# Heads of a graph attention stack: the weighted sum moved one step later in a 1-2-1-0 pattern, with W, projection, features and sides moved along

## The chip, the cores and the metric

One core of a Trainium2 chip. The metric is the device time of one execution in microseconds, the median of several runs. Engines are named as in the profile: PE (TensorE), DVE (VectorE), ACT (ScalarE), POOL (GpSimd), SP (SyncE, which here only loads and stores).

## The reference

Four graph layers, each followed by a residual and a layer norm, on x [16, 512, 64] and a 512 x 512 adjacency. The change is in the eight heads of the second:

```python
def gat_layer(x, graph, W, b):
    h = x @ W                                             # W [8 heads][64, 128]
    s = jnp.einsum('bnd,bmd->bnm', h, h) * graph
    s = jnp.where(s == 0.0, NEG_INF, s)
    a = jax.nn.softmax(s, axis=2)
    return jnp.einsum('bnm,bmd->bnd', a, h) + b
heads = jax.vmap(lambda W, b: gat_layer(flow_x, graph, W, b))(Wh, bh)
cat = jnp.moveaxis(heads, 0, 2).reshape(B, N, H * D)
x = jax.nn.leaky_relu(cat, negative_slope=0.01)
out = gat_layer(x, graph, W_out, b_out)                   # the outer attention
```

## The kernel before

Every engine has its own instruction list, written out by hand, and semaphores (`h_...`) tie them together. An engine takes its list strictly in order, so a wait holds back all that stands behind it.

The heads stage handles two heads at a time, a **pair** i (64 pairs, four to a batch), and each pair in four **steps** t = 0 to 3, one for each tile of 128 rows; g = 4i + t. Each engine runs a loop over g, and a job of an earlier pair is hung into certain steps. In PE's order in one step of the kernel before:
- the scores of tile t of both heads, six matmuls (L953 to L957), into banks 0 and 1, once DVE has reduced the step before;
- at t=3 **W** (L968): banks 6 and 7 from `pxn`, for pair i-2;
- the eight transposes (L752) of the exponentials of step g-2 into banks 2 and 3;
- at t=0 the **features** of pair i+1 (L934, L935) into bank 7;
- at t=1 the transposes of the **reciprocals** of the row sums, pair i-2, into bank 6 (L752, from `rcd`);
- once a batch, at t=2 (g % 16 = 10), the **sides**: x of the next batch transposed into bank 6 (L752, from `xd`); and at t=2 four steps on (g % 16 = 14) the **fold** product (L1002) into bank 6, from `gT2`;
- one of four parts of the **weighted sum** (L1012) into bank 4, first part at t=2, last at t=1 of the pair after;
- at t=1 the **projection** (L1022) of pair i-3 into bank 5.

ACT, in its step: copies of the transposed tiles (L671), at t=3 the bias on W's result (L680, `zz`), the two exponentials (L691), at t=0 `features_high` (L653, `hr`), at t=1 the copy of the reciprocals out of bank 6 (L700, `rcbc`), and once a batch `gT2` (L707), `side_high` (L648) and the copy into G (L716). DVE: two reductions (L1318) of the scores, at t=0 leaky ReLU on `zz` (L1323), at t=2 the multiply that makes `pxn` from bank 4 and `rcbc` (L1331), two passes that make the exponentials' input `ex` (L1337), at t=1 `features_low` (L1304, `hl`) and the reciprocal (L1347), once a batch `side_low` (L1299). POOL: three small operations that make the exponentials' bias `ng` (L458 to L463), at t=2 the reciprocals spread out into `rcd` (L436), and once a batch `stage_batch`.

The trace names tiles by their storage: `pxn` is z there, `zz` is hf, `rcbc` is hb, `wm_raw` is v_st_all, `gT2` is gT, and both halves of the sides are x_st_all.

Of the kernel before, what the change touches and what calls it, by code (L numbers as in the profile page):

```python
# [5 lines left out]
ALU = mybir.AluOpType  # L6
# [6 lines left out]
P = 128  # L13
# [13 lines left out]
HTAIL = 15  # L27
# [15 lines left out]
def gnn_stack_program(nc, x, adj, iv, W1, b1, W2, b2, Wh, bh, Wo, bo, W_l2, W_l3, a_l3, bias_l3, out):  # L43
    with ExitStack() as ctx:
# [302 lines left out]
        def _(pool):  # L347
# [91 lines left out]
            def heads_pool():  # L439
# [13 lines left out]
                for g in range(HSTEPS + HTAIL):  # L453
# [10 lines left out]
                    if t == 2 and 0 <= i - 1 < PAIRS:  # L464
                        copy_reciprocals(i - 1)
# [22 lines left out]
        def _(act):  # L488
# [155 lines left out]
            def heads_act():  # L644
# [16 lines left out]
                for g in range(HSTEPS + HTAIL):  # L661
# [32 lines left out]
                    if t == 0 and i + 1 < PAIRS:  # L694
                        features_high(i + 1)
                    if t == 1 and 0 <= i - 2 < PAIRS:
                        act.wait_ge(h_rcb_pe, i - 1)
                        if i - 2 >= 1:
                            act.wait_ge(h_pxn, i - 2)
                        act.copy(rcbc, banks[6][:, :]).then_inc(h_rcbc, 1)  # L700
                    if g % 16 == 10:
                        bg = (g - 26) // 16
                        if 0 <= bg < B:
                            act.wait_ge(h_G, 4 * bg + 4)
                            if bg >= 1:
                                act.wait_ge(h_gn_pe, bg)
                            act.copy(gT2[:, :], banks[5][:, :]).then_inc(h_gev, 1)  # L707
                        if g // 16 + 1 < B:
                            side_high(g // 16 + 1)
                    if g % 16 == 14:  # L710
                        bg = (g - 30) // 16
                        if 0 <= bg < B:
                            act.wait_ge(h_gn_pe, bg + 1)
                            if bg == 0:
                                act.wait_ge(s_normed, CHUNKS)
                            act.copy(G[:, bg * T * D:(bg + 1) * T * D], banks[6][:, 0:T * D]).then_inc(h_gn, 1)  # L716
# [33 lines left out]
        def _(pe):  # L750
# [170 lines left out]
            def heads_pe():  # L921
# [20 lines left out]
                for g in range(HSTEPS + HTAIL):  # L942
# [16 lines left out]
                    if t == 3 and 0 <= i - 2 < PAIRS:  # L959
                        iz = i - 2  # L960
                        pe.wait_ge(h_pxn, iz + 1)
                        pe.wait_ge(h_al, min(iz + 3, PAIRS))
                        pe.wait_ge(h_xl, min((g + 5) // 16 + 1, B))
                        if (g - 31) // 16 >= 0:
                            pe.wait_ge(h_gn, min((g - 31) // 16 + 1, B))
# [13 lines left out]
                    if t == 0 and i + 1 < PAIRS:  # L979
# [4 lines left out]
                    if t == 1 and 0 <= i - 2 < PAIRS:  # L984
                        ir = i - 2
                        pe.wait_ge(h_rcd, ir + 1)
                        if ir >= 1:
                            pe.wait_ge(h_z, 2 * ir)
# [419 lines left out]
```

## Time and profile before

| what | value |
|---|---|
| runs | 1720.88 us median of 3 (1712.52 to 1724.06) |
| profiled execution | 1721.86 us, span 1720.1 us |
| granted clock, mean | 0.925 |
| heads stage | 196 to 1238 us of the span |
| outer attention, third and last layer | 1262 to 1720 us |

The profiled execution lies 1 us above the median, and 1.8 us of it is outside the span. All times of the trace are counted from the start of the span.

### The profile page before, as it was taken

What the parts mean: (1) busy time and instruction counts of PE and PEld (TensorE: products, weight loads), DVE (VectorE), ACT (ScalarE), POOL (GpSimd) and SP (SyncE); (2) the same over time, 40 slices, a digit from 0 to 9 for tenths busy, and PEclk for the clock granted to TensorE, in tenths of its full rate; (3) what the DMA queues carried; (4) which work ended last, traced back from release to release, by engine and by line L of the source; (5) the groups of instructions that cost most, each with busy time, mean ns of one, the idle gap of its engine ahead of it and who ended that gap; (6) DMA issues with size and microseconds to landing.
All of it is one profiled execution on the core that took longest, in us unless ns stands there. A gap on an engine that the chain in (4) does not pass through costs nothing.

```text
span 1720.1 us, 28535 instructions
## 1 busy us (share of the span) xinstructions
PE 1511.6 (88%) x8508; PEld 932.9 (54%) x8508; DVE 1216.5 (71%) x2906; ACT 1114.4 (65%) x2449; POOL 570.4 (33%) x1130
## 2 busy tenths in 40 slices
PE   6999598998989989999899899899979995699992
PEld 5666344444544444444444444444447774578882
DVE  3343777777778777777777777777645888846676
ACT  3222477777777778777777777777745673467781
POOL 1100334344444344344334344444233551411010
PEclk9999699999999999999999999999966997868885
DMA  8000000000000000000000000000000000000002
GB/s 147 1 1 0 1 1 1 1 1 1 1 1 1 1 1 1 1 1 1 1 1 1 1 1 1 1 1 1 1 1 1 1 1 1 1 1 1 0 2 49
DMA packets 30731, 10.09 MB, mean 6 GB/s; under 512 B 29056, under 2 KB 30080, under 8 KB 30592
## 3 DMA queue, kind: packets, MB, share of 16 engines
q1 hardware_dynamic: 28608, 7.75, 2.4%
q8 instruction: 67, 1.10, 0.3%
q10 hardware_dynamic: 1984, 0.66, 0.2%
q14 instruction: 72, 0.59, 0.1%
HBM read 6.30 MB, written 2.10 MB: 5 GB/s over the span
## 4 chain that ended last, share of the span: by engine, by line
issue 36%; POOL 24%; PE 18%; DVE 6%; ACT 2%; POOLq 0%; DVEq 0%; ACTq 0%
POOL pb L458 7%; POOL pn L459 7%; PE bank L887 7%; PE bank L752 5%; POOL ng L463 5%; POOL rcd L436 4%; PE bank L858 2%; PE bank L857 1%; DVE X L1105 1%; PE bank L866 1%; PE bank L868 1%; DVE mean L1103 1%; DVE X L1124 1%; DVE vare L1110 1%; DVE v_st_all L1131 1%
## 5 line engine op out<-in xcount | busy, mean ns | idle before, releaser
L1318 DVE CUSTOM_DVE_ANT_0 sc<-bank,A 128x512 f32<-128x512 f32 x512 | 332.9, 688 | 204.7 <-PE bank L957 204.2
L691 ACT ACTIVATE pr<-ex,ng 128x512 f32<-128x512 f32 x512 | 366.8, 722 | 134.2 <-POOL ng L463 132.4
L752 PE MATMUL bank<-ident,pr 128*128 128x128 f32 x2560 | 382.0, 290 | 3.4 <-ACT pT_all L671 1.6
L752 PEld LDWEIGHTS bank<-ident,pr 128*128 128x128 f32 x2560 | 289.8, 147 | 155.5 <-issue 98.0
L671 ACT COPY pT_all<-bank 128x512 f32<-128x512 f32 x512 | 275.1, 592 | 119.2 <-PE bank L752 119.1
L1337 DVE SCALAR_TENSOR_TENSOR ex<-sc 128x512 f32<-128x512 f32 x512 | 331.8, 690 | 0.0
L458 POOL TENSOR_SCALAR pb<-mx 128x2 f32<-128x2 f32 x256 | 131.0, 512 | 590.4 <-DVE mx L1318 589.3
L1012 PE MATMUL bank<-pT_all,xd 128*64 128x512 f32 x1024 | 278.6, 621 | 44.1 <-DVE z L1331 42.9
L953 PEld LDWEIGHTS bank<-x_st_all,hr 64*128 64x128 f32 x512 | 48.3, 185 | 213.6 <-issue 205.3
L887 PE MATMUL bank<-hb,pT_all 128*128 128x64 f32 x1024 | 156.1, 307 | 0.4 <-ACT pT_all L604 0.4
L887 PEld LDWEIGHTS bank<-hb,pT_all 128*128 128x128 f32 x1024 | 153.9, 231 | 0.7 <-ACT pT_all L604 0.6
L459 POOL TENSOR_SCALAR pn<-mx 128x2 f32<-128x2 f32 x256 | 136.9, 535 | 0.0
L953 PE MATMUL bank<-x_st_all,hr 64*128 64x512 f32 x512 | 129.3, 501 | 5.7 <-DVE mx L1318 4.2
L390 POOL TENSOR_SCALAR ng<-mx 128x1 f32<-128x1 f32 x128 | 52.7, 412 | 236.6 <-DVE mx L1229 210.2
L604 ACT COPY pT_all<-bank 128x512 f32<-128x512 f32 x128 | 75.0, 586 | 58.3 <-PE bank L752 58.2
L1012 PEld LDWEIGHTS bank<-pT_all,xd 128*64 128x64 f32 x1024 | 52.4, 135 | 102.0 <-ACT pT_all L671 53.9
L463 POOL TENSOR_TENSOR ng<-pb,pn 128x2 f32<-128x2 f32 x256 | 96.0, 375 | 21.3
L955 PE MATMUL bank<-x_st_all,hl 64*128 64x512 f32 x512 | 102.1, 395 | 0.0
L957 PE MATMUL bank<-x_st_all,hr 64*128 64x512 f32 x512 | 101.9, 394 | 0.0
L968 PE MATMUL bank<-z,v_st_all 64*128 64x512 f32 x256 | 68.8, 611 | 37.1 <-DVE x_st_all L1299 29.9
L691 ACT ACTIVATION_READ_ACCUMULATOR pr<-ex,ng 128x1 f32 x512 | 99.4, 194 | 0.0
L1323 DVE SCALAR_TENSOR_TENSOR hf<-hf 128x512 f32<-128x512 f32 x128 | 82.5, 687 | 6.5 <-ACT hf L680 6.5
(168 smaller groups left out, 2274.8 us busy)
## 6 DMA issues: line engine op xcount, KB each, us to landing
G<-in_x_dram SPq DMA_DIRECT2D x4, 512.0 KB, 9.3
X<-in_x_dram SPq DMA_DIRECT2D x4, 512.0 KB, 6.8
out_dram<-X SPq DMA_DIRECT2D x16, 128.0 KB, 2.2
A<-in_adj_dram SPq DMA_DIRECT2D x4, 256.0 KB, 4.5
v_st_all<-in_L_gnn_Wh_dram ACTq DMA_DIRECT2D x4, 128.0 KB, 5.9
wo_all<-in_L_gnn_W_out_dram SPq DMA_DIRECT2D x1, 256.0 KB, 2.9
ex<-in_L_gnn_W_dram ACTq DMA_DIRECT2D x4, 32.0 KB, 7.5
bh_col<-in_L_gnn_bh_dram SPq DMA_DIRECT2D x8, 0.5 KB, 2.1
```

The source lines that it names most:

```text
L458: pool.tensor_scalar(pb[:, f, :], mx2[:, f, :], 0.0, GROW, ALU.is_equal, ALU.mult).then_inc(h_pb, 1)
L459: pool.tensor_scalar(pn[:, f, :], mx2[:, f, :], -GROW, None, ALU.mult).then_inc(h_pb, 1)
L463: pool.tensor_tensor(ng2[:, f, :], pb[:, f, :], pn[:, f, :], ALU.add).then_inc(h_ng, 1)
L671: act.copy(pT_all[:, iq % 2, h, :, tq * P:(tq + 1) * P], banks[2 + h][:, :].rearrange("p (m c) -> p m c", m=T)).then_inc(h_pt, 1)
L691: act.activation(pr[:, 2 * f + h, :], ex[:, 2 * f + h, :], ACT.Exp, bias=ng2[:, f, h:h + 1], scale=-GROW, accum_out=h_ls[:, i % 2, h, t:t ...
L752: return pe.transpose(to, of, ident[0:parts, 0:parts])
L887: mm = pe.matmul(banks[6 + slot][:, part * D:(part + 1) * D], pT[:, slot, m, part * P:(part + 1) * P], hb[:, slot, m, 0:D], start=(m == 0) ...
L953: pe.matmul(banks[h][:, :], hr[side[h], par, tile], xh[bp][side[h], :], start=True, stop=False)
L955: pe.matmul(banks[h][:, :], hl[side[h], par, tile], xh[bp][side[h], :], start=False, stop=False)
L1012: mm = pe.matmul(banks[4][h * D:(h + 1) * D, :], xd[:, ia // 4 % 2, m, 0, :], pT_all[:, ia % 2, h, m, :], start=(m == 0), stop=(m == T - 1))
L1318: dve.tensor_tensor_reduce(sc[:, 2 * f + h, :], banks[h][:, :], A[:, t, :], 1.0, LOWEST, ALU.mult, ALU.max, mx2[:, f, h:h + 1]).then_inc(h ...
L1337: dve.scalar_tensor_tensor(out=ex[:, 2 * f + h, :], in0=sc[:, 2 * f + h, :], scalar=0.0, in1=sc[:, 2 * f + h, :], op0=ALU.is_equal, op1=AL ...
```

## The change

Within the heads stage the work stays the same and its place changes:
- the weighted sum starts at t=3 in place of t=2; its four parts fall as 1, 2, 1 and 0 on t = 3, 0, 1 and 2;
- the reciprocals' transposes and ACT's copy of them go from t=1 for pair i-2 to t=2 for pair i-1; the POOL copy goes from t=2 to t=1; the wait of W for the copy, until now implied by `pxn`, is written out;
- features go from t=0 to t=1 on PE and ACT, their low half from t=1 to t=2 on DVE, ahead of L1337;
- the projection goes from t=1 to t=2, the sides' transposes and high half from g % 16 = 10 to 9, the fold product from 14 to 12, gT2 from 10 to 11;
- on DVE leaky ReLU, the reciprocal and both low halves now stand between the `pxn` multiply and L1337;
- the loop has 13 steps after the last scores in place of 15.

```diff
--- before.py
+++ after.py
@@ -24,7 +24,7 @@
 LOWEST = -3.0e38
 PAIRS = B * HEADS // 2
 HSTEPS = PAIRS * T
-HTAIL = 15
+HTAIL = 13
 SHRINK = 2.0 ** -40
 GROW = 2.0 ** 40
 
@@ -461,7 +461,7 @@
                         if g >= 2:
                             pool.wait_ge(h_E, 2 * (g - 2) + 2)
                         pool.tensor_tensor(ng2[:, f, :], pb[:, f, :], pn[:, f, :], ALU.add).then_inc(h_ng, 1)
-                    if t == 2 and 0 <= i - 1 < PAIRS:
+                    if t == 1 and 0 <= i - 1 < PAIRS:
                         copy_reciprocals(i - 1)
                     if g % 16 == 6 and 2 <= g // 16 + 1 < B:
                         stage_batch(g // 16 + 1)
@@ -691,29 +691,27 @@
                             act.activation(pr[:, 2 * f + h, :], ex[:, 2 * f + h, :], ACT.Exp,
                                            bias=ng2[:, f, h:h + 1], scale=-GROW,
                                            accum_out=h_ls[:, i % 2, h, t:t + 1]).then_inc(h_E, 1)
-                    if t == 0 and i + 1 < PAIRS:
+                    if t == 2 and 0 <= i - 1 < PAIRS:
+                        act.wait_ge(h_rcb_pe, i)
+                        if i - 1 >= 1:
+                            act.wait_ge(h_pxn, i - 1)
+                        act.copy(rcbc, banks[6][:, :]).then_inc(h_rcbc, 1)
+                    if t == 1 and i + 1 < PAIRS:
                         features_high(i + 1)
-                    if t == 1 and 0 <= i - 2 < PAIRS:
-                        act.wait_ge(h_rcb_pe, i - 1)
-                        if i - 2 >= 1:
-                            act.wait_ge(h_pxn, i - 2)
-                        act.copy(rcbc, banks[6][:, :]).then_inc(h_rcbc, 1)
-                    if g % 16 == 10:
-                        bg = (g - 26) // 16
-                        if 0 <= bg < B:
-                            act.wait_ge(h_G, 4 * bg + 4)
-                            if bg >= 1:
-                                act.wait_ge(h_gn_pe, bg)
-                            act.copy(gT2[:, :], banks[5][:, :]).then_inc(h_gev, 1)
-                        if g // 16 + 1 < B:
-                            side_high(g // 16 + 1)
...
+                    if g % 16 == 11 and 0 <= (g - 27) // 16 < B:
+                        bg = (g - 27) // 16
+                        act.wait_ge(h_G, 4 * bg + 4)
+                        if bg >= 1:
+                            act.wait_ge(h_gn_pe, bg)
+                        act.copy(gT2[:, :], banks[5][:, :]).then_inc(h_gev, 1)
+                    if g % 16 == 9 and g // 16 + 1 < B:
+                        side_high(g // 16 + 1)
+                    if g % 16 == 12 and 0 <= (g - 28) // 16 < B:
+                        bg = (g - 28) // 16
+                        act.wait_ge(h_gn_pe, bg + 1)
+                        if bg == 0:
+                            act.wait_ge(s_normed, CHUNKS)
+                        act.copy(G[:, bg * T * D:(bg + 1) * T * D], banks[6][:, 0:T * D]).then_inc(h_gn, 1)
 
             square(0, 2)
             square(0, 3)
@@ -959,10 +957,8 @@
                     if t == 3 and 0 <= i - 2 < PAIRS:
                         iz = i - 2
                         pe.wait_ge(h_pxn, iz + 1)
-                        pe.wait_ge(h_al, min(iz + 3, PAIRS))
-                        pe.wait_ge(h_xl, min((g + 5) // 16 + 1, B))
-                        if (g - 31) // 16 >= 0:
-                            pe.wait_ge(h_gn, min((g - 31) // 16 + 1, B))
+                        pe.wait_ge(h_al, min(i + 2, PAIRS))
+                        pe.wait_ge(h_rcbc, min(i, PAIRS))
                         for h in range(2):
                             rows = slice(h * D, (h + 1) * D)
                             pe.matmul(banks[6 + h][:, :], wm_raw[rows, iz % 4, h * HID:(h + 1) * HID], pxn[rows, :],
@@ -976,44 +972,48 @@
                             for m in range(T):
                                 mm = transpose(banks[2 + h][:, m * P:(m + 1) * P], pr[:, 2 * f + h, m * P:(m + 1) * P])
                             mm.then_inc(h_T, 1)
-                    if t == 0 and i + 1 < PAIRS:
+                    if t == 1 and i + 1 < PAIRS:
                         if i >= 3:
                             pe.wait_ge(h_z, 2 * (i - 2))
                         pe.wait_ge(h_al, i + 1)
                         features(i + 1)
-                    if t == 1 and 0 <= i - 2 < PAIRS:
-                        ir = i - 2
-                        pe.wait_ge(h_rcd, ir + 1)
-                        if ir >= 1:
-                            pe.wait_ge(h_z, 2 * ir)
+                    if g % 16 == 9 and g // 16 + 1 < B:
+                        if i >= 3:
+                            pe.wait_ge(h_z, 2 * (i - 2))
+                        sides(g // 16 + 1)
+                    if t == 2 and 0 <= i - 1 < PAIRS:
+                        pe.wait_ge(h_rcd, i)
+                        if i - 1 >= 2:
+                            pe.wait_ge(h_z, 2 * (i - 2))
+                        if g % 16 == 10 and g // 16 + 1 < B:
+                            pe.wait_ge(h_xl, g // 16 + 2)
+                        if g % 16 == 14 and (g - 28) // 16 >= 0:
+                            pe.wait_ge(h_gn, min((g - 28) // 16 + 1, B))
                         for tt in range(T):
-                            mm = transpose(banks[6][:, tt * P:(tt + 1) * P],
-                                           rcd[:, tt, :, :].rearrange("p u d -> p (u d)"))
+                            mm = transpose(banks[6][:, tt * P:(tt + 1) * P], rcd[:, tt, :, :].rearrange("p u d -> p (u d)"))
                         mm.then_inc(h_rcb_pe, 1)
-                    if g % 16 == 10 and g // 16 + 1 < B:
-                        if i - 2 >= 0:
-                            pe.wait_ge(h_rcbc, i - 1)
-                        sides(g // 16 + 1)
-                    if g % 16 == 14 and 0 <= (g - 30) // 16 < B:
-                        bg = (g - 30) // 16
+                    if g % 16 == 12 and 0 <= (g - 28) // 16 < B:
+                        bg = (g - 28) // 16
                         pe.wait_ge(h_gev, bg + 1)
-                        pe.wait_ge(h_rcbc, min(i - 1, PAIRS))
+                        pe.wait_ge(h_z, 2 * min(i - 2, PAIRS))
                         for tt in range(T):
                             mm = pe.matmul(banks[6][:, tt * D:(tt + 1) * D], gT2[:, tt * P:(tt + 1) * P], fold[:, :],
                                            start=True, stop=True)
                         mm.then_inc(h_gn_pe, 1)
-                    if 0 <= g - 6 < HSTEPS:
-                        ia, m = divmod(g - 6, T)
-                        if m == 0:
+                    ia = (g - 7) // T
+                    parts = {3: (0,), 0: (1, 2), 1: (3,), 2: ()}[t]
+                    if 0 <= ia < PAIRS and parts:
+                        if t == 3:
                             pe.wait_ge(h_pt, 8 * ia + 8)
                             if ia >= 1:
                                 pe.wait_ge(h_pxn, ia)
-                        for h in range(2):
-                            mm = pe.matmul(banks[4][h * D:(h + 1) * D, :], xd[:, ia // 4 % 2, m, 0, :],
-                                           pT_all[:, ia % 2, h, m, :], start=(m == 0), stop=(m == T - 1))
-                        if m == T - 1:
+                        for m in parts:
+                            for h in range(2):
+                                mm = pe.matmul(banks[4][h * D:(h + 1) * D, :], xd[:, ia // 4 % 2, m, 0, :],
+                                               pT_all[:, ia % 2, h, m, :], start=(m == 0), stop=(m == T - 1))
+                        if t == 1:
                             mm.then_inc(h_av, 1)
-                    if t == 1 and 0 <= i - 3 < PAIRS:
+                    if t == 2 and 0 <= i - 3 < PAIRS:
                         ig = i - 3
                         pe.wait_ge(h_lr, 2 * ig + 2)
                         if ig % 4 == 0 and ig >= 4:
@@ -1317,11 +1317,6 @@
                             dve.wait_ge(h_S, 2 * g + h + 1)
                             dve.tensor_tensor_reduce(sc[:, 2 * f + h, :], banks[h][:, :], A[:, t, :], 1.0, LOWEST, ALU.mult,
                                                      ALU.max, mx2[:, f, h:h + 1]).then_inc(h_mx, 1)
-                    if t == 0 and 0 <= i - 3 < PAIRS:
-                        for h in range(2):
-                            dve.wait_ge(h_z, 2 * (i - 3) + h + 1)
-                            dve.scalar_tensor_tensor(out=zz[:, h, :], in0=zz[:, h, :], scalar=0.01, in1=zz[:, h, :],
-                                                     op0=ALU.mult, op1=ALU.max).then_inc(h_lr, 1)
                     if t == 2 and 0 <= i - 2 < PAIRS:
                         ip = i - 2
                         dve.wait_ge(h_av, ip + 1)
@@ -1329,6 +1324,21 @@
                         if ip >= 1:
                             dve.wait_ge(h_Z, 2 * ip)
                         dve.tensor_tensor(pxn[:, :], banks[4][:, :], rcbc, ALU.mult).then_inc(h_pxn, 1)
+                    if t == 1 and 0 <= i - 1 < PAIRS:
+                        dve.wait_ge(h_E, 8 * i)
+                        if i - 3 >= 0:
+                            dve.wait_ge(h_rcd, i - 2)
+                        dve.reciprocal(h_rc[:, (i - 1) % 2, :, :].rearrange("p h t -> p (h t)"),
+                                       h_ls[:, (i - 1) % 2, :, :].rearrange("p h t -> p (h t)")).then_inc(h_rcp, 1)
+                    if t == 0 and 0 <= i - 3 < PAIRS:
+                        for h in range(2):
+                            dve.wait_ge(h_z, 2 * (i - 3) + h + 1)
+                            dve.scalar_tensor_tensor(out=zz[:, h, :], in0=zz[:, h, :], scalar=0.01, in1=zz[:, h, :],
+                                                     op0=ALU.mult, op1=ALU.max).then_inc(h_lr, 1)
+                    if t == 2 and i + 1 < PAIRS:
+                        features_low(i + 1)
+                    if g % 16 == 10 and g // 16 + 1 < B:
+                        side_low(g // 16 + 1)
                     if g < HSTEPS:
                         for h in range(2):
                             dve.wait_ge(h_mx, 2 * g + h + 1)
@@ -1337,18 +1347,6 @@
                             dve.scalar_tensor_tensor(out=ex[:, 2 * f + h, :], in0=sc[:, 2 * f + h, :], scalar=0.0,
                                                      in1=sc[:, 2 * f + h, :], op0=ALU.is_equal, op1=ALU.subtract)\
                                .then_inc(h_w, 1)
...
             heads_dve()
             dve.wait_ge(h_gn, B)
             attention(outer)
```

## Rows read from the trace of the kernel before

**Rows 1.** The page, part 1: busy us, share of the span, instructions.

```profile
PE 1511.6 (88%) x8508; PEld 932.9 (54%) x8508; DVE 1216.5 (71%) x2906; ACT 1114.4 (65%) x2449; POOL 570.4 (33%) x1130
```

**Rows 2.** Windows, heads stage: length, busy us by engine, granted clock.

```profile
core 0: us, PE busy (x) PEld busy (x) DVE busy (x) ACT busy (x) POOL busy (x), PEclk, DMA share, GB/s
196.00:1238.00 1042.00, 950.04 (x5618) 501.22 (x5614) 804.65 (x1860) 785.84 (x1828) 427.18 (x847) 0.99 0.00 1
```

**Rows 3.** Waits, 400 to 1200 us: total, times, longest.

```profile
PE bank L1012 <- DVE z L1331: 33.5, 36, 1.3
PE bank L968 <- DVE x_st_all L1299: 24.3, 12, 2.0
```

**Rows 4.** Timeline, PE, one pair and a tail row: start, us, instruction [idle before].

```profile
728.76 0.49 PE L953 MATMUL bank<-x_st_all,hr 64*128 64x512 f32 x2
729.66 1.09 PE L752 MATMUL bank<-ident,pr 128*128 128x128 f32 x8
731.15 1.08 PE L1012 MATMUL bank<-pT_all,xd 128*64 128x512 f32 x4
732.16 0.49 PE L953 MATMUL bank<-x_st_all,hr 64*128 64x512 f32 x2
736.38 0.50 PE L953 MATMUL bank<-x_st_all,hr 64*128 64x512 f32 x2
739.54 1.08 PE L1012 MATMUL bank<-pT_all,xd 128*64 128x512 f32 x4 [1.18 <-DVE z L1331]
740.55 0.50 PE L953 MATMUL bank<-x_st_all,hr 64*128 64x512 f32 x2
744.33 0.50 PE L953 MATMUL bank<-x_st_all,hr 64*128 64x512 f32 x2
...
1244.09 1.94 PE L1012 MATMUL bank<-pT_all,xd 128*64 128x512 f32 x8
```

**Rows 5.** Timeline, ACT and DVE, steps t=1 and t=2.

```profile
736.41 0.72 ACT L691 ACTIVATE pr<-ex,ng 128x512 f32<-128x512 f32 x1 [0.29 <-POOL ng L463]
737.48 0.69 DVE L1318 CUSTOM_DVE_ANT_0 sc<-bank,A 128x512 f32<-128x512 f32 x1 [0.76 <-PE bank L957]
737.84 0.57 ACT L700 COPY hb<-bank 128x512 f32<-128x512 f32 x1
738.71 0.69 DVE L1331 TENSOR_TENSOR z<-bank,hb 128x512 f32<-128x512 f32 x1
739.31 1.28 DVE L1337 SCALAR_TENSOR_TENSOR ex<-sc 128x512 f32<-128x512 f32 x2
740.08 0.72 ACT L691 ACTIVATE pr<-ex,ng 128x512 f32<-128x512 f32 x1 [0.71 <-POOL ng L463]
```

**Rows 6.** Timeline, W behind the sides, three batches, and the sum behind one.

```profile
626.82 1.13 PE L968 MATMUL bank<-z,v_st_all 64*128 64x512 f32 x4 [2.02 <-DVE x_st_all L1299]
...
691.23 0.69 DVE L1299 TENSOR_TENSOR x_st_all<-bank,x_st_all 128x512 fp32r<-128x512 f32 x1 [1.99 <-ACT x_st_all L648]
692.18 1.13 PE L968 MATMUL bank<-z,v_st_all 64*128 64x512 f32 x4 [2.02 <-DVE x_st_all L1299]
694.80 1.98 PE L1012 MATMUL bank<-pT_all,xd 128*64 128x512 f32 x4
...
759.10 1.13 PE L968 MATMUL bank<-z,v_st_all 64*128 64x512 f32 x4 [2.02 <-DVE x_st_all L1299]
```

**Rows 7.** Timeline, fold, W to the next scores, and ACT behind the exponentials.

```profile
706.64 1.08 PE L1002 MATMUL bank<-fold,gT 128*128 128x64 f32 x8 [0.18 <-ACT hb L700]
710.11 1.13 PE L968 MATMUL bank<-z,v_st_all 64*128 64x512 f32 x4 [0.48 <-ACT G L716]
711.17 1.09 PE L752 MATMUL bank<-ident,pr 128*128 128x128 f32 x8
712.19 1.08 PE L1012 MATMUL bank<-pT_all,xd 128*64 128x512 f32 x4
713.20 0.49 PE L953 MATMUL bank<-x_st_all,hr 64*128 64x512 f32 x2
...
746.57 1.08 ACT L671 COPY pT_all<-bank 128x512 f32<-128x512 f32 x2
```

More of the change, by code:

```diff
@@ L710, in heads_act @@
-                    if g % 16 == 14:
-                        bg = (g - 30) // 16
[L712 to L716, printed above, removed]
+                    if t == 2 and 0 <= i - 1 < PAIRS:
[3 more added lines that the diff above has]
+                        act.copy(rcbc, banks[6][:, :]).then_inc(h_rcbc, 1)
@@ L983, in heads_pe @@
                         features(i + 1)
-                    if t == 1 and 0 <= i - 2 < PAIRS:
-                        ir = i - 2
-                        pe.wait_ge(h_rcd, ir + 1)
-                        if ir >= 1:
-                            pe.wait_ge(h_z, 2 * ir)
+                    if g % 16 == 9 and g // 16 + 1 < B:
[10 more added lines that the diff above has]
+                            pe.wait_ge(h_gn, min((g - 28) // 16 + 1, B))
                         for tt in range(T):
-                            mm = transpose(banks[6][:, tt * P:(tt + 1) * P],
-                                           rcd[:, tt, :, :].rearrange("p u d -> p (u d)"))
+                            mm = transpose(banks[6][:, tt * P:(tt + 1) * P], rcd[:, tt, :, :].rearrange("p u d -> p (u d)"))
                         mm.then_inc(h_rcb_pe, 1)
-                    if g % 16 == 10 and g // 16 + 1 < B:
-                        if i - 2 >= 0:
-                            pe.wait_ge(h_rcbc, i - 1)
-                        sides(g // 16 + 1)
-                    if g % 16 == 14 and 0 <= (g - 30) // 16 < B:
-                        bg = (g - 30) // 16
+                    if g % 16 == 12 and 0 <= (g - 28) // 16 < B:
+                        bg = (g - 28) // 16
                         pe.wait_ge(h_gev, bg + 1)
-                        pe.wait_ge(h_rcbc, min(i - 1, PAIRS))
+                        pe.wait_ge(h_z, 2 * min(i - 2, PAIRS))
                         for tt in range(T):
@@ L1339, in heads_dve @@
                                .then_inc(h_w, 1)
-                    if t == 1 and i + 1 <= PAIRS:
-                        if i + 1 < PAIRS:
-                            features_low(i + 1)
-                    if t == 1 and 0 <= i - 1 < PAIRS:
-                        dve.wait_ge(h_E, 8 * i)
-                        if i - 3 >= 0:
-                            dve.wait_ge(h_rcd, i - 2)
-                        dve.reciprocal(h_rc[:, (i - 1) % 2, :, :].rearrange("p h t -> p (h t)"),
-                                       h_ls[:, (i - 1) % 2, :, :].rearrange("p h t -> p (h t)")).then_inc(h_rcp, 1)
-                    if g % 16 == 10 and g // 16 + 1 < B:
-                        side_low(g // 16 + 1)
             heads_dve()
```

## The prediction

> **What bounds the kernel now.** I began with the page. TensorE (PE) is busy for 88% of the span [rows 1], but a share says nothing about a stage, so I cut the span by the stages of the program. The heads stage fills 196 to 1238 us at a mean granted clock of 0.99, with PE busy 950 of 1042 us [rows 2]. About 92 us of PE idle time is therefore all that an ideal order of the same work could give back. The waits name it: in 400 to 1200 us the weighted sum (L1012) waited 36 times for pxn (the tile that the trace calls z), 33.5 us, and W (L968) waited 12 times, 24.3 us, for the low half of the sides [rows 3].
>
> Next I read the timeline of one ordinary pair. The four steps begin where their scores matmuls (L953) begin: 728.76, 732.16, 736.38 and 740.55, and the next pair begins at 744.33 [rows 4]. The steps t=0, 1, 2, 3 take 3.40, 4.22, 4.17 and 3.78 us, together 15.57. In t=0, 1 and 3 PE goes from one job to the next. In t=2 it stands for 1.18 us in front of the weighted sum, whose first part may not overwrite bank 4 until VectorE (DVE) has made pxn [rows 4]. The other engines have room: it is the order on PE that sets the pair.
>
> **Part 1, the weighted sum leaves t=2.** Its first part now comes at t=3, a step after the multiply that it waits for, so the 1.18 us stall goes. Before counting it I asked which wait is late next. PE's own work in the new pair is made of these pieces:
> - t=0 holds scores, transposes and two parts of the sum. Scores to transposes 0.90 (728.76 to 729.66); transposes to sum 1.02 (711.17 to 712.19); a second part adds 0.86 (eight matmuls 1.94 less four 1.08); sum to next scores 1.01 (712.19 to 713.20). Sum 3.79 [rows 4, 7].
> - t=1 holds scores, transposes, features and one part, which is what t=0 holds now: 3.40 [rows 4].
> - t=2 holds scores, transposes, the reciprocals' transposes and the projection, no sum. The present t=1 does these and one part (0.86 to 1.02) in 4.22, so about 3.3 [rows 4].
> - t=3 is as it is, 3.78.
>
> That makes 14.3 us, a gain of about 1.3 per pair if nothing else were late.
>
> **Part 2, the reciprocals come one step before W, and share its bank.** This decides. The reciprocals of pair i-1 are transposed into bank 6 on PE at t=2, ScalarE (ACT) copies them out (rcbc) at its own t=2, behind both exponentials of that step, and W at t=3 of the same pair writes bank 6. The new wait on h_rcbc for min(i, PAIRS) counts the copy of this very pair (the copy at pair index i is the i-th). Before, the copy stood two steps ahead of W and was never late. Now the path from the scores of t=2 to W is a fixed chain, and each link has a row:
> - scores to first reduction 1.10 (736.38 to 737.48); two reductions 1.23 (to the pxn multiply at 738.71); pxn 0.60 (to 739.31) [rows 4, 5];
> - features_low, moved ahead of the L1337 pair: another DVE pass of the same shape as pxn, 0.60;
> - first L1337 to first exponential 0.77 (739.31 to 740.08). The bias (ng) can't be later than it is now, 2.60 after the first reduction, while the weights now come 3.20 after it, so the weights are last;
> - two exponentials 1.43 (736.41 to 737.84), the rcbc copy 0.57, and 0.14 to PE (pxn ends 739.40, PE starts 739.54) [rows 4, 5].
>
> In sum 6.44 us after the scores of t=2. PE would reach W at about 3.3 + 0.8 = 4.1, so it stands for some 2.2 us (its last scores end a little later than the issue of W would be). W, the transposes and one part up to the next scores take 3.09 (710.11 to 713.20) [rows 7]. From the scores of t=2 to those of t=0 that is 9.53. The pair becomes 3.79 + 3.40 + 9.53 = 16.72, against 15.57: 1.15 longer. W runs behind 62 pairs while scores still follow: 62 x 1.15 = **+71 us**. Everything behind W in PE's queue (transposes, sum, the next scores) moves with it, and with the scores DVE and ACT.
>
> What must hold for this: hr, which ACT copies behind the exponentials of t=1, has to be there when DVE wants it. It is ready at 4.25 + 1.43 + 0.57 = 6.25 after the scores of t=1, which is 2.85 after those of t=2, and DVE wants it at 1.10 + 1.23 + 0.60 = 2.93 [rows 4, 5]. That is close; if it is later by 0.3 the chain is longer by that. Leaky ReLU (zz) before L1337 at t=0 is already so; moving it behind the multiply changes nothing, as the two never fall in one step. The small reciprocal ahead of L1337 at t=1 costs 0.1 to 0.2 on DVE, hidden under PE's t=1. The Pool copy of the reciprocals at t=1 stands behind ng of that step and has over 2 us until the next maxima; PE needs it only at its t=2. Projection at t=2 waits for zz of t=0, long made. I take all of these at nothing; their cover is PE's wait for W, which would hide them even if each were 0.5.
>
> **Part 3, once a batch.** Now a batch takes 65.36 us between two W's behind the sides (626.82 to 692.18), 62.28 for four ordinary pairs and 3.08 more, most of it the 2.02 us wait of W for the sides' low half [rows 6]. After the change the sides are transposed at t=1 (half of eight transposes, 0.51) and their low half adds one DVE pass (0.60) ahead of L1337 in the chain above: 1.11. The reciprocals' transposes then wait for that low half, to about 4.4 after the scores; the next scores come at about 5.9 and W could start at 6.7, below the chain's 7.04, so nothing more. In the next pair the fold product moves to t=0, but its operand gT2 is copied by ACT behind the exponentials of the step before. These end 2.24 after the scores of t=0 (744.33 to 746.57) [rows 4, 7]; with 0.57 and 0.14 the fold starts at 2.95, runs 1.08 [rows 7], and the sum follows with 1.87: 5.90 against 3.79, 2.11 more. Together 3.22 against 3.08, +0.14 a batch: **+2 us**. No cover hides the fold's wait: it stands in t=0 on PE.
>
> **Part 4, the tail.** HTAIL falls by two steps that hold little but the end of the last pair's chain; bound 0 to -8 (two steps of about 3.9), I take **-2**, since that chain itself (sum, pxn, W, projection) keeps its length.
>
> **Part 5, the clock.** The trace shows what a stall of this size can do. After the wait of 2.02 at 692.18 the sum of that step took 1.98 instead of 1.08 [rows 4, 6], which is the lower of the clock's two levels (1.2 and 2.4 GHz), and the distance to the next such W is 66.92 instead of 65.36: a fall costs 1.56 [rows 6]. Of the 14 such waits in the stage (1.91 to 2.02 long) 3 were followed by one (near 497, 694 and 957 us); none of the 1.18 us waits was. The new stall is about 2.2 long and comes 62 times. At one in four that is 15 falls in place of 3: 12 x 1.56 = **+19 us**. Bounds: none (-5) and all (+92).
>
> Trainium skill, "TensorE: Matmul & The Clock Gate", section "HAM oscillation — how this bites in real kernels": a kernel that leaves PE waiting once per tile can fall back to the half rate in every single tile. By that rule each of the 62 stalls would be followed by a fall, and the sum would be some 73 us above mine; three falls behind fourteen like waits speak for less than the rule, so it is a rival below.
>
> **Sum.** 1721.86 (the profiled execution) + 71 + 2 - 2 + 19 = 1811.9. The median of the runs is 1 us lower: **1811**. Runs of this kernel lie 11.5 us apart (1712.5 to 1724.1), so under 1% (17 us) is what can't be told from no change.
>
> **Rivals.**
> - *The clock falls at nearly each stall.* 59 more falls than now in place of 12: 1811 + 47 x 1.56 = **1884**. For it: stalls are longer and denser than the ones that were followed by a fall. Against: 11 of 14 were not. Chance 0.12.
> - *A shorter chain.* If DVE needs hl not before L1337 on the path, or the exponentials start on the bias, the chain is 5.84 and the pair 16.12: 62 x 0.55 = 34 in place of 71, **1774**. Against: L1337 stands behind it in DVE's queue. Chance 0.14.
> - *The wait is hidden, faster than before.* If the rcbc copy were done before PE reaches W, the pair would be 14.3 and the time 1721 - 62 x 1.3, some 80 less, **1640**. It decides at 4.1 us after the scores of t=2; the gain would be lost at 5.3. The exponentials alone end at 5.7 in the chain. Chance 0.03.
> - *One wait for another.* W starts at about 5.3 and the pair stays 15.6: **1721**. It needs a chain 1.15 shorter, two of its DVE passes. Chance 0.04.
> - *Forecast*, 1795 to 1835: chance 0.67.
>
> The range leaves out the two cheap cases and the far end of the clock's: **1767 to 1865**. Slower by over 1% 0.93, within 0.04, faster 0.03.
>
> **What would show it.** Right: L968 idle some 2.2 us in every pair, released by ACT's rcbc copy (named hb) or counted as issue; the wait of L1012 on DVE gone; a distance of 16.7 between pairs; L1002 waiting some 1.2 for gT once a batch; ACT's order at t=2 exponential, exponential, hb, then W. Wrong: pairs at 14.3 to 15.6, or at 16.7 but with a mean clock well below 0.97 in the stage, which would put the clock's term too low; hr late on DVE at t=2 would make the chain longer than 6.44.

## The result, and the profile after

The changed kernel takes 1811.85 us (median of 4 runs, 1800.57 to 1817.59), the kernel before 1722.47 (4 runs). The ratio is 1.0523, 95% interval 1.0457 to 1.0589. Two later repeats gave 1.0603 and 1.0583. The forecast was 1811. The profiled execution took 1811.61, 89.75 more than that of before; its span is 1809.8.

Below is PE in one ordinary pair of the changed kernel (timeline: start, us, instruction, idle before), which answers to [rows 4, 7]. L951, L964, L750 and L1000 are the lines that were L953, L968, L752 and L1002.

```profile
704.17 0.49 PE L951 MATMUL bank<-x_st_all,hr 64*128 64x512 f32 x2
705.06 1.09 PE L750 MATMUL bank<-ident,pr 128*128 128x128 f32 x8
706.08 1.94 PE L1012 MATMUL bank<-pT_all,xd 128*64 128x512 f32 x8
707.95 0.50 PE L951 MATMUL bank<-x_st_all,hr 64*128 64x512 f32 x2
...
711.34 0.50 PE L951 MATMUL bank<-x_st_all,hr 64*128 64x512 f32 x2
...
713.70 1.08 PE L1022 MATMUL bank<-hf,wo_all 128*64 128x512 f32 x4
...
714.70 0.50 PE L951 MATMUL bank<-x_st_all,hr 64*128 64x512 f32 x2
...
717.85 1.13 PE L964 MATMUL bank<-z,v_st_all 64*128 64x512 f32 x4 [2.18 <-ACT hb L698]
...
720.94 0.50 PE L951 MATMUL bank<-x_st_all,hr 64*128 64x512 f32 x2
```

The four steps take 3.78, 3.39, 3.36 and 6.24, together 16.77 (forecast 16.72; 15.57 before). This is the pair ahead of a sides' pair, where the wait is 2.18; in the other ordinary pairs it is 2.10 and the pair 16.70. The wait for the pxn multiply is gone from t=2, and in its place W stands 2.18 us for the rcbc copy that the trace calls hb. ACT and DVE in t=2 of the same pair show the chain, link by link, and answer to [rows 5]:

```profile
712.45 0.69 DVE L1318 CUSTOM_DVE_ANT_0 sc<-bank,A 128x512 f32<-128x512 f32 x1 [0.81 <-PE bank L955]
...
713.68 0.69 DVE L1326 TENSOR_TENSOR z<-bank,hb 128x512 f32<-128x512 f32 x1
...
714.28 0.68 DVE L1304 TENSOR_TENSOR hl<-bank,hr 128x512 fp32r<-128x512 f32 x1
...
714.88 1.36 DVE L1347 SCALAR_TENSOR_TENSOR ex<-sc 128x512 f32<-128x512 f32 x2
...
715.72 0.72 ACT L691 ACTIVATE pr<-ex,ng 128x512 f32<-128x512 f32 x1 [0.72 <-issue]
...
717.14 0.56 ACT L698 COPY hb<-bank 128x512 f32<-128x512 f32 x1
```

From the scores of t=2 (711.34) the links are 1.11, 1.23, 0.60, 0.60, 0.84, 1.42, 0.56 and 0.15: 6.51, and 6.43 in the pairs whose wait is 2.10 (forecast 6.44). hr was there in time, as hl (L1304) starts right behind the multiply.

PE's waits for other engines in 400 to 1200 us (total, times, longest) answer to [rows 3]:

```profile
PE bank L964 <- ACT hb L698: 70.4, 33, 2.2
PE bank L750 <- DVE x_st_all L1299: 26.1, 11, 2.4
PE bank L1000 <- ACT gT L706: 9.9, 11, 0.9
```

The second and third come once a batch: the reciprocals' transposes wait for the sides' low half, and the fold product for gT2. This is one sides' pair and the fold behind it:

```profile
732.92 0.63 PE L750 MATMUL bank<-ident,rcd 128*128 128x128 f32 x4 [2.37 <-DVE x_st_all L1299]
...
734.52 0.80 PE L951 MATMUL bank<-x_st_all,hr 64*128 64x512 f32 x2
...
735.96 1.91 PE L964 MATMUL bank<-z,v_st_all 64*128 64x512 f32 x4
737.80 1.09 PE L750 MATMUL bank<-ident,pr 128*128 128x128 f32 x8
...
739.83 0.50 PE L951 MATMUL bank<-x_st_all,hr 64*128 64x512 f32 x2
...
742.72 1.10 PE L1000 MATMUL bank<-fold,gT 128*128 128x64 f32 x8 [0.89 <-ACT gT L706]
...
745.62 0.50 PE L951 MATMUL bank<-x_st_all,hr 64*128 64x512 f32 x2
```

Behind the wait of 2.37 the scores take 0.80 in place of 0.50 and W 1.91 in place of 1.13: PE runs at the lower of its two levels for a while. The window from those scores to the end of W (length, busy us by engine, granted clock) has the granted clock at 0.50:

```profile
734.52:737.80 3.28, 3.28 (x12) 1.48 (x10) 1.49 (x5) 0.93 (x3) 0.09 (x1) 0.50 0.00 0
```

The heads stage holds all of the loss and more; what lies behind it runs the same code. The windows of that rest, before and after (length, busy us, granted clock):

```profile
1255.50:1720.10 464.60, 386.09 (x2208) 316.88 (x2208) 325.80 (x900) 270.42 (x524) 121.39 (x252) 0.78 0.02 5
```

```profile
1358.70:1809.80 451.10, 373.84 (x2208) 306.69 (x2208) 326.25 (x900) 269.85 (x524) 122.04 (x252) 0.80 0.02 6
```

It was 13.5 us shorter at the higher granted clock. The change doesn't make that: from the last of the 62 pxn multiplies described below to the end of the span it is 490.9 us before, but 473.7 in e2, which has the same tail as the kernel before, and 477, 483 and 473 in three traces of the changed kernel (this one, e5 and e10).

To split the heads stage I took the distances between the starts of the pxn multiplies (there is one in each pair, 62 of them up to the last pair with scores). 61 distances sum to 999.6 us before and 1104.0 after. A **fall** is a distance behind whose wait the trace's granted clock stands at 0.50 for a stretch; in the ordinary pairs it is about 1.5 above the others of its column (18.22 or 18.28 in place of 16.70). The table goes by the place of the pair in its batch. The columns for pairs 0, 1 and 3 give the distance without a fall. The column of the sides and the fold gives the mean of its 14 full distances, falls included, and the next one how many of the 14 were falls.

| kernel | pair 0 | pair 1 | pair 2 to 3 (sides, fold), mean | falls in its 14 | pair 3 | 61 distances | falls in 44 of pairs 0, 1 and 3 |
|---|---|---|---|---|---|---|---|
| before | 15.57 | 15.57 | 18.21 | 3 | 16.32 | 999.6 | 0 |
| after | 16.70 | 17.22 | 20.47 | 14 | 16.70 | 1104.0 | 12 |
| e1 | 14.57 | 15.01 | 20.25 | 12 | 14.56 | 979.2 | 0 |
| e2 | 14.73 | 14.73 | 21.31 | 14 | 17.18 | 1044.5 | 6 |
| e3 | 16.11 | 16.55 | 19.13 | 5 | 16.11 | 1034.1 | 0 |
| e4 | 16.00 | 16.53 | 19.76 | 8 | 16.00 | 1039.9 | 0 |
| e6 | 14.56 | 15.01 | 18.30 | 5 | 14.56 | 949.0 | 0 |
| e7 | 14.56 | 15.00 | 15.20 | 0 | 14.56 | 903.5 | 0 |
| e8 | 16.62 | 17.13 | 21.35 | 10 | 16.62 | 1089.4 | 0 |
| e9 | 16.62 | 17.13 | 21.21 | 7 | 16.62 | 1087.7 | 0 |

The first two distances stand in no column. Before, the 11 distances of the sides and the fold without a fall have a mean of 17.86.

### The profile page after: what moved, and what is told of

Its sections match the earlier page's. It is cut to its first block, busy times and chain, and to the rows that moved or that the text cites. A ratio compares the mean times of both kernels' runs of the same rounds, so it can differ in the third digit from the quotient of the medians.

```text
span 1809.8 us, 28475 instructions
## 1 busy us (share of the span) xinstructions
PE 1540.3 (85%) x8508; PEld 938.0 (52%) x8508; DVE 1215.2 (67%) x2906; ACT 1114.4 (62%) x2449; POOL 517.7 (29%) x1130
## 4 chain that ended last, share of the span: by engine, by line
PE 40%; issue 13%; DVE 8%; ACT 8%; POOL 4%; ACTq 0%; DVEq 0%; POOLq 0%
PE bank L750 11%; PE bank L1012 8%; PE bank L885 6%; PE bank L964 3%; PE bank L951 3%; ACT pr L691 2%; ACT pT_all L671 2%; PE bank L856 2%; PE bank L955 2%; DVE sc L1318 1%; PE bank L953 1%; POOL pb L458 1%; POOL pn L459 1%; PE bank L855 1%; PE bank L1022 1%
## 5 line engine op out<-in xcount | busy, mean ns | idle before, releaser
L750 PE MATMUL bank<-ident,pr 128*128 128x128 f32 x2560 | 386.3, 293 | 1.3 <-ACT pT_all L671 0.7
L750 PEld LDWEIGHTS bank<-ident,pr 128*128 128x128 f32 x2560 | 294.4, 148 | 165.0 <-issue 155.4
L1012 PE MATMUL bank<-pT_all,xd 128*64 128x512 f32 x1024 | 265.3, 619 | 0.0
L964 PE MATMUL bank<-z,v_st_all 64*128 64x512 f32 x256 | 84.7, 739 | 100.6 <-ACT hb L698 100.6
L951 PEld LDWEIGHTS bank<-x_st_all,hr 64*128 64x128 f32 x512 | 49.9, 191 | 221.0 <-issue 214.2
L885 PE MATMUL bank<-hb,pT_all 128*128 128x64 f32 x1024 | 147.6, 296 | 0.0
L885 PEld LDWEIGHTS bank<-hb,pT_all 128*128 128x128 f32 x1024 | 145.2, 219 | 0.0
L951 PE MATMUL bank<-x_st_all,hr 64*128 64x512 f32 x512 | 133.9, 519 | 5.9 <-DVE mx L1318 4.4
L953 PE MATMUL bank<-x_st_all,hl 64*128 64x512 f32 x512 | 105.2, 406 | 0.0
L955 PE MATMUL bank<-x_st_all,hr 64*128 64x512 f32 x512 | 104.7, 404 | 0.0
L1012 PEld LDWEIGHTS bank<-pT_all,xd 128*64 128x64 f32 x1024 | 57.1, 137 | 79.0 <-issue 75.4
L964 PEld LDWEIGHTS bank<-z,v_st_all 64*128 64x128 f32 x256 | 25.7, 218 | 124.0 <-issue 120.1
```

The costliest lines, as they stand in the source:

```text
L750: return pe.transpose(to, of, ident[0:parts, 0:parts])
L885: mm = pe.matmul(banks[6 + slot][:, part * D:(part + 1) * D], pT[:, slot, m, part * P:(part + 1) * P], hb[:, slot, m, 0:D], start=(m == 0) ...
L951: pe.matmul(banks[h][:, :], hr[side[h], par, tile], xh[bp][side[h], :], start=True, stop=False)
L955: pe.matmul(banks[h][:, :], hr[side[h], par, tile], xl[bp][side[h], :], start=False, stop=True)\
L964: pe.matmul(banks[6 + h][:, :], wm_raw[rows, iz % 4, h * HID:(h + 1) * HID], pxn[rows, :], start=True, stop=True).then_inc(h_Z, 1)
L1012: mm = pe.matmul(banks[4][h * D:(h + 1) * D, :], xd[:, ia // 4 % 2, m, 0, :], pT_all[:, ia % 2, h, m, :], start=(m == 0), stop=(m == T - 1))
```

## The experiments

Each was timed beside the kernel before on the same chip, three rounds; the ratio is to that kernel, whose median there was 1711 to 1714.

**e1: the rcbc copy ahead of the exponentials.**

```diff
+                    if t == 2 and 0 <= i - 1 < PAIRS:      # ACT, now ahead of the exponentials
+                        act.wait_ge(h_rcb_pe, i)
+                        if i - 1 >= 1:
+                            act.wait_ge(h_pxn, i - 1)
+                        act.copy(rcbc, banks[6][:, :]).then_inc(h_rcbc, 1)
                     if g < HSTEPS:
                         f = g % 2
                         act.wait_ge(h_ng, g + 1)
...
-                    if t == 2 and 0 <= i - 1 < PAIRS:
-                        act.wait_ge(h_rcb_pe, i)
-                        if i - 1 >= 1:
-                            act.wait_ge(h_pxn, i - 1)
-                        act.copy(rcbc, banks[6][:, :]).then_inc(h_rcbc, 1)
```

> The changed kernel with one reorder: at t=2 ACT makes the rcbc copy ahead of both exponentials of the step, not behind them. Theory (the new wait of W for the rcbc copy behind two exponentials makes the loss): the copy ends about 4.1 us after the scores of t=2, PE reaches W at 4.16, the ordinary pair falls from 16.77 to about 14.5, the sides' pair keeps its 2.4 us wait of the reciprocals' transposes; a batch of about 64 in place of 71.3, total about 1700. Rival (the 1-2-1-0 order itself, or the features moved on DVE, makes the loss): the pair stays above 16, total above 1790.

Measured: 1688.16 us, ratio 0.984 [0.976, 0.992]; ordinary pair 14.57. Five lines moved within one engine's list turn a 5% loss into a gain of 1.6% over the kernel before. The timeline of its t=3 shows W without a wait:

```profile
828.47 0.51 PE L951 MATMUL bank<-x_st_all,hr 64*128 64x512 f32 x2
828.65 1.28 DVE L1347 SCALAR_TENSOR_TENSOR ex<-sc 128x512 f32<-128x512 f32 x2
828.65 0.61 ACT L686 COPY hb<-bank 128x512 f32<-128x512 f32 x1
...
829.41 1.13 PE L964 MATMUL bank<-z,v_st_all 64*128 64x512 f32 x4
829.41 0.72 ACT L696 ACTIVATE pr<-ex,ng 128x512 f32<-128x512 f32 x1 [0.15 <-issue]
```

The copy (L686) lies in front of the first exponential (L696), in time that ACT had spent idle, and ends 0.15 before W starts. W still starts only 4.29 after the scores of t=2, where an earlier copy lets it start at 4.16 (the sides' pair of e7), so the copy holds it by 0.13 even here. In the ordinary pair, then, the moved sum and the moved features make no loss; the place of one copy did. The sides' pair keeps its long wait.

**e2: the weighted sum alone moved, on the kernel before.**

```diff
-                    if 0 <= g - 6 < HSTEPS:
-                        ia, m = divmod(g - 6, T)
...
+                    ia = (g - 7) // T
+                    parts = {3: (0,), 0: (1, 2), 1: (3,), 2: ()}[t]
+                    if 0 <= ia < PAIRS and parts:
...
```

> The kernel before with the weighted sum alone in its 1-2-1-0 order; reciprocals, features, sides, projection where they were. Theory: the 1.18 us stall of t=2 goes, the ordinary pair falls from 15.57 to about 14.9; but the sides' and the fold's pairs, whose t=2 and t=3 are set by ACT's late copies, do not gain and carry the second part in t=0 (+0.86 each), so a batch stays at about 65.6 and the total at 1715 to 1730. Rival (the moved sum itself makes the loss of the change): well above 1750. Rival (moving the sum is worth its whole 1.3 per pair): about 1645.

Measured: 1747.73 us, ratio 1.0193 [1.0123, 1.0264]. The ordinary pair is 14.73, near the 14.9 expected, but the total missed my 1715 to 1730. The two pairs of the batch lost more than the second part in t=0. The wait of W grew from 2.02 [rows 6] to 3.72, as PE came earlier to a low half that comes when it came before (W starts 7.16 after the scores of t=2 in both), and the next pair's wait to 1.71 to 1.73. PE ran at the lower level behind every one of these long waits, and behind 6 of the next pair's 14. Two rows of one batch show both; 2.08 is W at the lower level:

```profile
711.57 2.08 PE L968 MATMUL bank<-z,v_st_all 64*128 64x512 f32 x4 [3.72 <-DVE x_st_all L1301]
...
731.47 2.08 PE L968 MATMUL bank<-z,v_st_all 64*128 64x512 f32 x4 [1.71 <-ACT G L716]
```

So Part 1 of the change alone is worth 0.84 an ordinary pair, and without a cure for the batch's late copies the kernel is slower with it.

**e3: features_low behind L1337 again.**

```diff
-                    if t == 2 and i + 1 < PAIRS:
-                        features_low(i + 1)
...
                                .then_inc(h_w, 1)
+                    if t == 2 and i + 1 < PAIRS:
+                        features_low(i + 1)
```

> The changed kernel with features_low at t=2 put back behind the L1337 pair on DVE. Theory (every link between the scores of t=2 and the rcbc copy counts in full): the chain is one DVE pass (0.60) shorter, W starts about 5.9 after the scores of t=2, the pair falls to about 16.15, total about 1775. Rival (the bias ng or something else holds the exponentials): no change, about 1811.

Measured: 1737.41 us, ratio 1.0138 [1.0061, 1.0215]; pair 16.11, W's wait 1.51. The chain shortened by the full length of the pass. The total gained some 70 us in place of 36: 61 x 0.59 is 36, and the rest is that none of the ordinary pairs fell (12 before this edit, about 18 us) and that the sides' pair had a shorter wait too (1.77 in place of 2.37) and fewer falls.

**e4: the rcbc copy between the exponentials.**

```diff
                         for h in range(2):
+                            if h == 1:
+                                rc_copy(g)                  # the rcbc copy of t=2
                             act.wait_ge(h_w, 2 * g + h + 1)
```

> The changed kernel with the rcbc copy between the two exponentials of t=2. Theory: a dose of the cure, the chain is one exponential (0.72) shorter, the pair about 16.05, total about 1767. Rival (the wait of W is not what sets the pair): no change, about 1811.

Measured: 1747.60 us, ratio 1.0179 [1.0102, 1.0256]; pair 16.00, 0.70 less: one exponential. Again no falls in these pairs; W's wait is 1.39 to 1.53. With e1 and e3 this gives four lengths of the chain from the scores of t=2 to W, 6.43, 5.84, 5.73 and 4.29, and four pairs that follow it, 16.70, 16.11, 16.00 and 14.57. A shorter chain was one of my rivals: had it been shorter the time would have been lower, and by more than that rival's 1774, since the falls would have gone with it.

**e5 and e10: the changed kernel again.** 

> The changed kernel again, on the chip of the two runs below, as their anchor. Expected: ordinary pair 16.77, ratio to the kernel before about 1.05; its waits of 2.1 to 2.2 us in front of W are followed by a fall of the clock in some 5 to 15 of the 46 ordinary pairs, where the 1.5 us waits of e3 and e4 had none.

> The changed kernel as anchor on the chip of the two runs above: ordinary pair 16.7 to 16.8 with 3 to 9 falls, sides' pair 18.1 to 20.5, total 1800 to 1820.

Measured: 1814.26 us, ratio 1.0603 [1.0469, 1.0736], and 1807.59 us, ratio 1.0583 [1.0474, 1.0692]. The fastest ordinary distance is 16.70 in both, to the hundredth; the falls number 6 and 16 among 44, against 12 in the first trace. So the chain is fixed and the falls are not: "3 to 9" for e10 was too narrow.

**e6: gT2 ahead of the exponentials as well (on e1).**

```diff
+                    if g % 16 == 11 and 0 <= (g - 27) // 16 < B:   # ACT, now ahead of the exponentials
+                        bg = (g - 27) // 16
+                        act.wait_ge(h_G, 4 * bg + 4)
+                        if bg >= 1:
+                            act.wait_ge(h_gn_pe, bg)
+                        act.copy(gT2[:, :], banks[5][:, :]).then_inc(h_gev, 1)
                     if g < HSTEPS:
```

> e1 with ACT's gT2 copy at t=3 ahead of the exponentials too. Theory: the fold product no longer waits, its pair falls from 16.46 to about 15.5, 15 batches give about 15 us less than e1. Rival (the exponentials that are now later make W or the next scores late): no gain or a loss.

Measured: 1655.87 us, ratio 0.9688 [0.9594, 0.9782]. The mean of the sides' and fold's column went from 20.25 to 18.30, 1.95 in place of the 1.0 expected. Between distances without a fall it is 1.18 (18.91 to 17.73); the rest is that 5 of 14, in place of 12, are falls. The wait of 2.37 in front of the reciprocals' transposes is the same in both kernels, so why fewer of them are followed by a fall stays open.

**e7: the sides one step earlier too.**

```diff
-                    if g % 16 == 9 and g // 16 + 1 < B:      # ACT side_high, PE sides
+                    if g % 16 == 8 and g // 16 + 1 < B:
...
                         if i >= 3:
                             pe.wait_ge(h_z, 2 * (i - 2))
+                        else:
+                            pe.wait_ge(h_rcbc, i - 1)
                         sides(g // 16 + 1)
...
-                    if g % 16 == 10 and g // 16 + 1 < B:     # DVE side_low
+                    if g % 16 == 9 and g // 16 + 1 < B:
```

> The kernel of the run above with the sides' transposes and high half one step earlier (g % 16 = 8) and their low half at 9. Theory: the reciprocals' transposes no longer wait 2.4 us for the low half, the fall of the clock behind that wait goes, the sides' pair falls from 17.5 to 19.0 to about 15.1, a batch to about 60; total about 1630, some 5 per cent under the kernel before. Rival (the sides' pair is held by something else, ACT's or DVE's extra pass): stays above 16.5.

Measured: 1613.36 us, ratio 0.9405 [0.9289, 0.9521]. The column of the sides and the fold is 15.20, no distance in the stage shows a fall, and PE's waits for the other engines in 400 to 1100 us have shrunk to one:

```profile
PE bank L964 <- ACT hb L686: 0.3, 1, 0.3
```

This is the best version: 6% under the kernel before. The order that the change chose can pay; two copies stood behind exponentials that they don't need, and the sides came one step late for it. Whether the old order with the same cures would gain as much no run tests.

**e8: six matmuls of no use in front of W's wait.** Their result goes to bank 4, which the next sum overwrites.

```diff
                         pe.wait_ge(h_al, min(i + 2, PAIRS))
+                        if g < HSTEPS:
+                            for _ in range(6):
+                                pe.matmul(banks[4][:, :], hr[0:D, i % 2, 0:P], xh[i // 4 % 2][0:D, :],
+                                          start=True, stop=True)
                         pe.wait_ge(h_rcbc, min(i, PAIRS))
```

> The changed kernel with six matmuls of no use in front of W's wait for the rcbc copy (scores operands into bank 4, overwritten by the next sum), so that PE is busy for about 1.3 of the 2.1 to 2.2 us. Theory (the wait sets the pair, and its idle time is what the clock falls behind): the ordinary pair stays at 16.7 to 16.8, but none of the 46 ordinary pairs shows a fall; the sides' pair keeps its own; about 10 us less than the changed kernel. Rival A (PE's own work sets the pair): the pair grows by 1.3, total near 1890. Rival B (the falls have another cause): as many falls as in the changed kernel, 3 to 9.

Measured: 1799.57 us, ratio 1.0524 [1.0418, 1.0630], against 1.0583 for the changed kernel on the same chip; the two intervals overlap. PE does 1.5 us more in each pair and the pair is not longer, 16.62 in place of 16.70; the wait left over is 0.64 in this pair (0.62 to 0.79 in all):

```profile
822.12 1.54 PE L963 MATMUL bank<-x_st_all,hr 64*128 64x512 f32 x6
824.30 1.13 PE L968 MATMUL bank<-z,v_st_all 64*128 64x512 f32 x4 [0.64 <-ACT hb L698]
```

None of the 44 distances shows a fall, 16 did in the changed kernel on the same chip (e10). So PE's own work doesn't set the pair, and the falls follow the idle time in front of W. The column of the sides and the fold grew by 0.95 against e10, as W of the sides' pair has no spare time for six more matmuls. The 61 distances sum to 1089.4, against 1110.6 in e10 and 1104.0 and 1092.7 in the other two traces of the changed kernel, so the gain is small, and a run of the changed kernel with few falls comes close to it.

**e9: five more in front of the reciprocals' transposes, once a batch.**

```diff
                         if g % 16 == 10 and g // 16 + 1 < B:
+                            pe.wait_ge(h_pxn, i - 1)
+                            for _ in range(5):
+                                pe.matmul(banks[4][:, :], hr[0:D, i % 2, 0:P], xh[i // 4 % 2][0:D, :],
+                                          start=True, stop=True)
                             pe.wait_ge(h_xl, g // 16 + 2)
```

> The same, and five more such matmuls once a batch in front of the reciprocals' transposes, behind the pxn multiply, while they wait 2.4 us for the sides' low half. Theory: the fall behind that wait goes too, W of the sides' pair starts at 7.0 to 7.1 after the scores of t=2 in place of 7.4 and is followed by the next scores after 3.1 in place of 3.9; the sides' pair falls from 18.1 to 20.5 to about 17.9, some 15 to 20 us less than the run above. Rival: no change, the pair's extra time is not the clock.

Measured: 1793.99 us, ratio 1.0512 [1.0380, 1.0645]; column of the sides and the fold 21.21 against 21.35 in e8. The 15 to 20 us didn't come. Of the 15 sides' pairs 7 had a fall, against 10 in e8, and those without one are no shorter (20.42 against 20.27). The trace of one pair with a fall:

```profile
725.50 1.40 PE L995 MATMUL bank<-x_st_all,hr 64*128 64x512 f32 x5 [1.18 <-DVE z L1334]
726.83 0.86 PE L750 MATMUL bank<-ident,rcd 128*128 128x128 f32 x4
727.62 1.97 PE L1030 MATMUL bank<-hf,wo_all 128*64 128x512 f32 x4
729.52 0.79 PE L951 MATMUL bank<-x_st_all,hr 64*128 64x512 f32 x2
```

The filler may start only behind the pxn multiply, so 1.18 us of idle time are left, and in these seven the level still drops at the transposes behind it (the projection takes 1.97 in place of 1.08). Before the change waits of 1.18 had no fall behind them [rows 4]. Idle time alone is thus not the whole account of this place.

## Why the prediction held, and where it did not

**The chain (+71).** Shown. The pair is 16.70 where I had 16.72, the chain 6.43 in those pairs where I had 6.44, and e1, e3 and e4 move the pair by 2.13, 0.59 and 0.70 when one link or all of it is taken away. That gives 61 x (16.70 - 15.57) = 69 us.

**The batch (+2).** The step that missed: the clock behind the batch's wait was put at nothing. I wrote of the sides' pair that "the next scores come at about 5.9 and W could start at 6.7, below the chain's 7.04, so nothing more". The scores came at 5.96 (728.56 to 734.52), as worked out, but the wait of 2.37 in front of the transposes was followed by the lower level. W began at 7.40, and from W to the next scores it was 3.87 in place of 3.09. By the table the batch pairs carry (17.22 - 16.70) + (20.47 - 16.70) = 4.29 over ordinary ones, against 3.05 before where no fall followed (2.29 and 0.76): +1.24, 15 times, **+19**. One batch of the changed kernel had the wait without the fall, in the trace of e10:

```profile
1032.96 0.63 PE L750 MATMUL bank<-ident,rcd 128*128 128x128 f32 x4 [2.38 <-DVE x_st_all L1299]
...
1034.52 0.50 PE L951 MATMUL bank<-x_st_all,hr 64*128 64x512 f32 x2
...
1035.63 1.13 PE L964 MATMUL bank<-z,v_st_all 64*128 64x512 f32 x4
...
1038.72 0.50 PE L951 MATMUL bank<-x_st_all,hr 64*128 64x512 f32 x2
```

Its scores of t=2 start at 1028.60, so W starts at 7.03 (forecast 7.04) and the next scores come 3.09 behind it; the distance is 19.32 in place of 20.47. Without falls the batch pairs thus carry 3.14 against 3.05, as forecast (3.22 against 3.08). The order of the batch was right, and all but about 1 us of the 19 is the clock, 1.15 in each of 15 sides' pairs. I had charged the clock to W's wait alone and left out this one, which is longer. The fold's pair came as forecast (5.79, by 739.83 to 745.62, for 5.90).

**The clock (+19).** One fall in four of W's waits was the guess; 12 of 44 it was, and 6 and 16 in the other two traces. 12 x 1.5 is 18, less 5 for the three falls of before: **+13**. With the sides' pairs the stage had 28 falls in place of the 15 forecast, and its mean granted clock (window of the stage after: length, busy us, granted clock) was 0.95, under the 0.97 that I had named as the mark of too low a term:

```profile
196.00:1341.00 1145.00, 991.17 (x5618) 517.00 (x5618) 802.71 (x1859) 786.24 (x1827) 373.53 (x847) 0.95 0.00 1
```

The rival "nearly each stall" did not come true for the ordinary pairs, yet at the longer wait of the sides' pair it did, in 44 of 45 batches of three traces. The rule of the Trainium skill that stands beside it ("TensorE: Matmul & The Clock Gate", section "HAM oscillation — how this bites in real kernels") was taken too far in the prediction. The DMA waits in that section's example are about 3 to 5 us. Those of PE here are 2.10 to 2.38, and 12 of 44 in the ordinary pairs were followed by a fall. In e7 no stall is left and no fall either.

**The rest (-2).** The tail ran 0.5 us shorter. The layers behind the heads ran 13.5 shorter, at a higher granted clock that the change doesn't explain. So the stage lost 104 where the forecast had 92. Of these 69 + 19 + 13 are placed, and about 3 lie in the first pairs and the last; 15 came back outside the stage. That 1811 was met to the microsecond is therefore luck: two misses, about +12 in the stage and -13 behind it, that cancel. The chain term is what was right. In the two repeats the medians lie 101 and 94 us apart, against 89 here; the intervals overlap, so the loss is 90 to 100 us.

The rivals of the other side ("hidden", 1640) failed where I put their point: the copy was not done at 4.1 us. e1, which makes it so, shows that the estimate of 14.3 for PE's own work was close (14.57, with W held by 0.13).

## What to carry to other kernels

When a job on the bounding engine is moved, look at what it shares a buffer with: the wait that is late next is often a copy on a quieter engine that stands behind long work it doesn't need. Sum the whole chain to it, since its length doesn't shrink when the bounding engine arrives sooner, and then move the copy, not the job. A stall that recurs costs its length and, now and then, a stretch at the lower clock level; charge that to every long wait, those that come once a batch too.

## What the runs showed of the hardware

- Waits of PE of 2.10 to 2.25 us, once a pair of 16.7 us, were followed by the lower of its two levels (granted clock 0.50) 6, 12 and 16 times in 44, in three traces of one kernel. Waits of 1.39 to 1.53 (e3 and e4, one of 1.71) and of 0.62 to 0.79 (e8) were not followed by it once in 44 each. Such a stretch costs 1.5 to 1.6 us there.
- The same wait of 2.37 us in the sides' pair was followed by it in 44 of 45 cases in three traces of the changed kernel, but in 13 of 15 in e1, 10 in e8, 9 in e4 and 5 in e6. The length of a wait alone does not tell whether the level falls. A fall costs 1.15 us there in the changed kernel (20.47 against 19.32) and 1.6 in e1 and e6.
- Useless matmuls in a wait can remove the falls behind it: e8 did 1.5 us more PE work per pair without a longer pair, and its 61 pairs took 3 to 21 us less than those of the changed kernel in its three traces.
- Open: why in e9 the level still dropped behind 1.18 us of idle time and five useless matmuls in 7 of 15 batches, where 1.18 us before the change did no harm, and why e6 has fewer falls than e1 behind the same wait. No run here tells it.
